# Taller shift operands, more filling products, the order of the first loads, and which PSUM banks an expert's two products take

## Chip, cores and metric

One Trainium2 chip, all of its 8 NeuronCores. Each core computes 2 of the 16 batches with weights that it loads whole; the cores don't talk to each other. The time is that of the slowest core on the device, in microseconds (us), as the median of several runs.

## What is computed

Two layers of a transformer block over x (16 batches, 128 tokens, width 128). Each layer adds a cross-attention with 16 heads of width 8 and then a mixture of 8 experts of which 2 count:

```python
x = x + _L0_xcond_ref(_layernorm(x), ctx, ctx, tau, delta, ...)      # attention
x = x + _L0_ffn_ref(_layernorm(x), Wg, W1, b1, W2, b2)                # experts, relu
x = x + _L1_xcond_ref(_layernorm(x), ctx, ctx, tau, delta, ...)
x = x + _L1_ffn_ref(_layernorm(x), Wg, bg, W1, b1, W2, b2)            # experts, gelu
# attention
scores = scores * tau + delta                 # tau per batch, delta per key
a = softmax(scores / sqrt(8)); out = einsum(a, v) @ Wo.T + bo
# experts: h = act(x @ W1[e] + b1[e]); y = h @ W2[e]; out = sum over e of gate[e] * (y + b2[e])
```

All experts are computed for all tokens; the gate is zero for the six that don't count.

## The kernel before, in words

**Names.** A core's two batches are b = 0 and 1, the layers 0 and 1, the experts e = 0 to 7. Everything is float32, and each float32 product shows in the profile as two passes. TensorE works through a list written out by hand, ORDER (L73), whose entries are pieces `kind:layer,batch,...`. `run` (L312) turns a piece into products. ScalarE, VectorE and GpSimd have their own written-out lists of calls (L536, L773, L301). There is no scheduler: each engine runs its list in order and stops where a semaphore isn't there yet.

**Attention.** `xT1` turns the normalised x, `q` makes the queries of two of four head groups (a half), `key0` and `key1` the keys. The keys get a row that carries delta, laid down by the `shift` product: an operand `shifts_sb` of 2 rows times 256 columns (L323). `rows` (L327) spreads bias rows over the partitions in the same way. `A` are the first scores (L371), whose maxima VectorE takes (`maximum`, L645); `mT` turns the maxima, VectorE adds them to the queries (`queries_with_maxima`), and `B` are the scores again, less their maxima (L386). ScalarE takes the exponential, `PV` weighs the values, `pT` and `oT` turn, `wo` projects, and VectorE adds to x (`add_to_stream`, L684). Before `A`, `keys` (L581) and `queries` (L633) on VectorE, and the other half of the queries on ScalarE, bring the products from PSUM to SBUF.

**Experts.** `xT2` turns the second normalised x, `lg` makes the router's logits, and the router is a chain of 13 (layer 0) or 16 (layer 1) small operations on VectorE (`router`, L689), which in layer 1 wait for an exponential on GpSimd (L290); `gT` and `gb` add the experts' second biases. For each expert there are two halves of first products, `H:layer,b,e,half`, each of two 128x128 products (L432), which ScalarE takes out with bias and activation (`hidden_units`, L524), and two halves of second products, `Y`, summed in one bank (L439), which VectorE weighs and adds to x (`weigh`, L759). A piece in this text is one `H` or one `Y`.

**Banks.** PSUM has 8 banks; batch 0 uses 4 to 7, batch 1 uses 0 to 3. `banks_of` (L98) says which bank a piece takes, and TensorE waits before a piece until the reader of that bank's last content is done. Before, the halves of first products take the first and second bank of the batch's four in turn, and the sums of even and odd experts the third and fourth.

**Filling.** `fill` pieces are bf16 products of zeros (128x256, L319) that nobody reads. They stand where TensorE would wait.

**Loads.** SyncE issues x of batch 0, then the second part of `early` (x of batch 1, tau, the attention biases; 74.5 KB), then `ident_q` (identity and layer 0's query weights, 128 KB), the other attention weights, and the experts. ScalarE issues `ctx_w` (context and key weights) and `shifts`.

**Start on VectorE and GpSimd.** VectorE takes the statistics of a batch, GpSimd the inverse deviation (`inverse_deviation`, L286), VectorE normalises (L616). `query_biases` (L763) makes tau times the scale and the query biases.

Of the kernel before, what the change touches and what calls it, by code (L numbers as in the profile page):

```python
# [10 lines left out]
ACT = mybir.ActivationFunctionType  # L11
# [3 lines left out]
P = 128  # L15
# [58 lines left out]
fill:15,7,0 shift:0 key0:0,0 xT1:0,0 key0:0,1 q:0,0,0 q:0,0,1 key0:1,0 xT1:0,1 A:0,0 key0:1,1 q:0,1,1 value:0 rows:0 fill:4,0,1  # L74
mT:0,0,0 mT:0,0,1 q:0,1,0 fill:3,2,2 B:0,0,0 B:0,0,1 A:0,1 PV:0,0,0 PV:0,0,1 PV:0,0,2 pT:0,0,0 pT:0,0,1 PV:0,0,3 fill:2,5,3
pT:0,0,2 pT:0,0,3 value:1 fill:2,2,4 mT:0,1,0 mT:0,1,1 oT:0,0 key1:0 fill:2,7,5 wo:0,0 key1:1 key1:2 key1:3 B:0,1,0 B:0,1,1
xT2:0,0 fill:7,4,6 lg:0,0 H:0,0,0,0 PV:0,1,0 PV:0,1,1 H:0,0,0,1 PV:0,1,2 PV:0,1,3 pT:0,1,0 pT:0,1,1 H:0,0,1,0 pT:0,1,2 pT:0,1,3
H:0,0,1,1 Y:0,0,0,0 oT:0,1 H:0,0,2,0 Y:0,0,0,1 wo:0,1 H:0,0,2,1 Y:0,0,1,0 H:0,0,3,0 Y:0,0,1,1 H:0,0,3,1 Y:0,0,2,0 xT2:0,1
H:0,0,4,0 Y:0,0,2,1 lg:0,1 H:0,0,4,1 Y:0,0,3,0 H:0,0,5,0 Y:0,0,3,1 H:0,0,5,1 Y:0,0,4,0 H:0,0,6,0 Y:0,0,4,1 gT:0,0 H:0,0,6,1
H:0,1,0,0 gb:0,0 H:0,0,7,0 Y:0,0,5,0 H:0,0,7,1 Y:0,0,5,1 Y:0,0,6,0 Y:0,0,6,1 Y:0,0,7,0 Y:0,0,7,1 H:0,1,0,1 H:0,1,1,0 Y:0,1,0,0  # L80
H:0,1,1,1 Y:0,1,0,1 xT1:1,0 H:0,1,2,0 Y:0,1,1,0 q:1,0,0 q:1,0,1 H:0,1,2,1 H:0,1,3,0 Y:0,1,1,1 A:1,0 H:0,1,3,1 H:0,1,4,0
Y:0,1,2,0 Y:0,1,2,1 H:0,1,4,1 Y:0,1,3,0 mT:1,0,0 mT:1,0,1 H:0,1,5,0 H:0,1,5,1 B:1,0,0 B:1,0,1 H:0,1,6,0 H:0,1,6,1 Y:0,1,3,1
PV:1,0,0 PV:1,0,1 Y:0,1,4,0 PV:1,0,2 PV:1,0,3 pT:1,0,0 pT:1,0,1 gT:0,1 pT:1,0,2 Y:0,1,4,1 pT:1,0,3 Y:0,1,5,0 H:0,1,7,0 oT:1,0
H:0,1,7,1 gb:0,1 wo:1,0 Y:0,1,5,1 Y:0,1,6,0 Y:0,1,6,1 Y:0,1,7,0 Y:0,1,7,1 xT2:1,0 lg:1,0 H:1,0,0,0 H:1,0,0,1 H:1,0,1,0 Y:1,0,0,0
xT1:1,1 H:1,0,1,1 Y:1,0,0,1 q:1,1,0 q:1,1,1 H:1,0,2,0 H:1,0,2,1 Y:1,0,1,0 A:1,1 H:1,0,3,0 H:1,0,3,1 Y:1,0,1,1 Y:1,0,2,0
# [12 lines left out]
def banks_of(piece):  # L98
# [53 lines left out]
def build(nc, early, ctx_w, ident_q, shifts, late, b2, attn_w, experts, out):  # L152
    stack = ExitStack()
    with stack:
# [101 lines left out]
        def y_of(layer, b, e):  # L256
            return bank[first_bank(b) + 2 + e % 2][:, 0:P]
# [613 lines left out]
```

## Time and profile before

| | us |
|---|---|
| median of 3 runs | 110.33 (109.74 to 110.44) |
| the profiled execution | 109.71 |
| its span, slowest core | 107.9 |
| spans of the 8 cores | 106.4 to 107.9 |
| TensorE busy | 102.8 (95% of the span) |
| ScalarE busy | 61.2 (57%) |
| VectorE busy | 60.2 (56%) |
| GpSimd busy | 11.3 (10%) |

The profiled execution's own time holds 1.8 us more than its span: what lies before the first and after the last instruction. Loads run until about 32 us, at 320 to 345 GB/s. Durations of products overlap, so that the length of a piece is read from the chain, where each entry counts only until the next. The granted clock in the cores' view is a mean; at the start the level is read from how long a pass takes.

### The profile page before, as it was taken

What the parts mean: (1) busy time and instruction counts of PE and PEld (TensorE: products, weight loads), DVE (VectorE), ACT (ScalarE), POOL (GpSimd) and SP (SyncE); (2) the same over time, 40 slices, a digit from 0 to 9 for tenths busy, and PEclk for the clock granted to TensorE, in tenths of its full rate; (3) what the DMA queues carried; (4) which work ended last, traced back from release to release, by engine and by line L of the source; (5) the groups of instructions that cost most, each with busy time, mean ns of one, the idle gap of its engine ahead of it and who ended that gap; (6) DMA issues with size and microseconds to landing.
All of it is one profiled execution on the core that took longest, in us unless ns stands there. A gap on an engine that the chain in (4) does not pass through costs nothing.

```text
span 107.9 us, 2868 instructions; the slowest of 8 cores (106.4 to 107.9 us)
## 1 busy us (share of the span) xinstructions
PE 102.8 (95%) x1077; PEld 92.0 (85%) x1077; DVE 60.2 (56%) x212; ACT 61.2 (57%) x181; POOL 11.3 (10%) x21
## 2 busy tenths in 40 slices
PE   6998999999999999999999998999999999999991
PEld 4597867587799999999998896899986999999990
DVE  5755693977856472544752377784913467712321
ACT  2335047304966777277458941784499646777650
POOL 8810000002002000020000002800000024100000
PEclk9999999999999999999999999999999999999999
DMA  2789999999982000000000000000000000000000
GB/s 56 156 254 323 339 316 325 302 332 345 339 292 106 3 0 0 6 0 0 0 0 6 0 0 6 0 3 0 6 0 0 0 0 9 24 0 0 0 6 24
DMA packets 3489, 9.66 MB, mean 89 GB/s; under 512 B 394, under 2 KB 1298, under 8 KB 3476
## 3 DMA queue, kind: packets, MB, share of 16 engines
q1 hardware_dynamic: 3328, 9.27, 27.4%
q8 instruction: 9, 0.15, 0.6%
q10 hardware_dynamic: 148, 0.20, 0.5%
q14 instruction: 4, 0.03, 0.1%
HBM read 9.34 MB, written 0.13 MB: 88 GB/s over the span
## 4 chain that ended last, share of the span: by engine, by line
PE 92%; DVE 2%; ACT 2%; issue 1%
PE bank L432 28%; PE bank L439 26%; PE bank L319 6%; PE bank L386 4%; PE bank L360 4%; PE bank L395 4%; PE bank L371 3%; PE bank L401 3%; PE bank L333 2%; PE bank L379 2%; PE bank L340 2%; ACT probs L500 1%; PE bank L354 1%; PE bank L323 1%; PE bank L409 1%
## 5 line engine op out<-in xcount | busy, mean ns | idle before, releaser
L524 ACT ACTIVATE hidden<-bank,late_sb 128x128 f32<-128x128 f32 x128 | 39.2, 366 | 21.3 <-PE bank L432 21.0
L432 PE MATMUL bank<-xt,w_sb 128*128 128x128 f32 x256 | 38.5, 279 | 0.3 <-ACT hidden L524 0.3
L439 PE MATMUL bank<-w_sb,hidden 128*128 128x128 f32 x256 | 37.2, 277 | 0.1
L432 PEld LDWEIGHTS bank<-xt,w_sb 128*128 128x128 f32 x256 | 32.9, 192 | 1.0 <-ACT hidden L524 0.5
L439 PEld LDWEIGHTS bank<-w_sb,hidden 128*128 128x128 f32 x256 | 32.7, 192 | 0.6 <-DVE early_sb L759 0.2
L759 DVE SCALAR_TENSOR_TENSOR early_sb<-bank,gates,early_sb 128x128 f32<-128x128 f32 x32 | 11.2, 349 | 19.2 <-PE bank L439 18.8
L645 DVE TENSOR_REDUCE max_cols<-bank 128x4 f32<-128x512 f32 x16 | 10.1, 685 | 4.9 <-PE bank L371 4.9
L286 POOL TENSOR_TENSOR rstd<-var_eps,minus_half 128x1 f32<-128x1 f32 x8 | 4.4, 549 | 77.9 <-DVE var_eps L612 77.8
L500 ACT ACTIVATE probs<-bank 128x512 f32<-128x512 f32 x16 | 8.4, 602 | 5.4 <-PE bank L386 5.4
L319 PE MATMUL bank<-warm 128*128 128x256 bf16 x41 | 7.5, 327 | 1.1 <-DVE warm L770 1.1
L319 PEld LDWEIGHTS bank<-warm 128*128 128x128 bf16 x41 | 4.7, 120 | 2.7 <-DVE warm L770 1.1
L395 PE MATMUL bank<-probs,v_sb 128*32 128x128 f32 x128 | 5.4, 280 | 0.1
L360 PE MATMUL bank<-xt,spread_sb 128*128 128x128 f32 x32 | 5.3, 313 | 0.0
L371 PE MATMUL bank<-k_tile,q_tile 32*128 32x128 f32 x128 | 4.7, 282 | 0.5 <-DVE q_tile L633 0.5
L486 ACT ACTIVATE q_tile<-bank,q_bias,tau_sc 128x128 f32<-128x128 f32 x8 | 3.2, 454 | 3.3 <-PE bank L360 3.3
L360 PEld LDWEIGHTS bank<-xt,spread_sb 128*128 128x128 f32 x32 | 4.8, 227 | 0.1
L371 PEld LDWEIGHTS bank<-k_tile,q_tile 32*128 32x128 f32 x128 | 4.0, 186 | 0.9 <-issue 0.7
L386 PE MATMUL bank<-q_max,k_tile 32*128 32x128 f32 x128 | 4.7, 283 | 0.0
L386 PEld LDWEIGHTS bank<-q_max,k_tile 32*128 32x128 f32 x128 | 4.0, 186 | 0.8 <-issue 0.6
L633 DVE TENSOR_SCALAR q_tile<-bank,tau_sc,q_bias 128x128 f32<-128x128 f32 x8 | 2.9, 405 | 2.8 <-PE bank L360 2.8
L658 DVE COPY heads_t<-bank 128x128 f32<-128x128 f32 x12 | 3.2, 288 | 1.8 <-PE bank L395 1.8
L395 PEld LDWEIGHTS bank<-probs,v_sb 128*32 128x32 f32 x128 | 2.9, 108 | 1.4 <-ACT probs L500 0.3
(87 smaller groups left out, 97.2 us busy)
## 6 DMA issues: line engine op xcount, KB each, us to landing
w_sb<-experts SPq DMA_DIRECT2D x16, 512.0 KB, 14.4
attn_w_sb<-attn_w SPq DMA_DIRECT2D x1, 384.0 KB, 6.2
ctx_sb<-ctx_w ACTq DMA_DIRECT2D x1, 192.0 KB, 3.0
ident_sb<-ident_q SPq DMA_DIRECT2D x1, 128.0 KB, 4.3
out<-early_sb SPq DMA_DIRECT2D x2, 64.0 KB, 1.6
late_sb<-late SPq DMA_DIRECT2D x1, 76.0 KB, 6.2
early_sb<-early SPq DMA_DIRECT2D x1, 74.5 KB, 3.1
early_sb<-early SPq DMA_DIRECT2D x1, 64.0 KB, 2.7
```

The lines of the kernel that those rows point to most:

```text
L286: pool.tensor_tensor(rstd[:, at], var_eps[:, at], minus_half[:, at], ALU.pow).then_inc(rstd_ready[b], 1)
L319: pe.matmul(bank[piece[2]][:, 0:T], warm[:, 0:P], warm[:, :], start=True, stop=True)
L360: last = pe.matmul(bank_of(piece)[:, columns(n)], spread_unit(layer, "q", 2 * half + n), xt[:, b, :], start=True, stop=True)
L371: last = pe.matmul(bank[first_bank(b) + u][:, columns(j)], q_tile[quadrant(u), b, j, :], k_tile[quadrant(u), layer, b, j, :], start=True, ...
L386: last = pe.matmul(bank[first_bank(b) + u][:, columns(j)], k_tile[quadrant(u), layer, b, j, :], q_max[quadrant(u), b, j, :], start=True, s ...
L395: last = pe.matmul(bank_of(piece)[quadrant(j), 0:P], v_sb[:, layer, b, HG * j + u, :], probs[:, b, u, columns(j)], start=True, stop=True)
L432: last = pe.matmul(bank_of(piece)[:, columns(n)], w_sb[:, layer, e, columns(2 * half + n)], xt2[:, b, :], start=True, stop=True)
L439: last = pe.matmul(y_of(layer, b, e), hidden_of(layer, b, e)[:, c, :], w_sb[:, layer, e, FF + c * P:FF + (c + 1) * P], start=c == 0, stop= ...
L500: act.activation(probs[:, b, u, :], bank[n][:, :], ACT.Exp).then_inc(reading(("B", layer, b, 0), n), 1)
L524: ins = act.activation(hidden_of(layer, b, e)[:, c, :], bank_of(piece)[:, columns(n)], (ACT.Relu, ACT.Gelu)[layer], bias=late_sb[:, C_B1 + ...
L645: dve.tensor_reduce(max_cols[:, b, :, at], bank[n][:, :].rearrange("p (j s) -> p j s", s=P), AX.X, ALU.max, negate=True)\
L759: dve.scalar_tensor_tensor(out=X[:, b, :], in0=y_of(layer, b, e), scalar=gates[:, b, e:e + 1], in1=X[:, b, :], op0=ALU.mult, op1=ALU.add). ...
```

## The change

1. `shifts_sb` has 128 rows instead of 2. GpSimd clears it as its first work, and ScalarE's load of the two real rows waits for that. The `shift` and `rows` products then run over 128 rows.
2. The first filling has 17 products instead of 15; in all there are 46 instead of 41: 1 more ahead of `A`, 6 instead of 4 and 7 instead of 3 between `A` and `B` of the first batch, 2 instead of 6 in the dense part.
3. `ident_q` is loaded ahead of the second part of `early`, and `query_biases` waits for the latter.
4. Halves of first products take three banks in turn, `(2e + half) mod 3`; the sums of all experts take the batch's fourth; `gT` moves from the fourth to the third.
5. The three lists are written in another order, in which the two halves of an expert's sum mostly stand together.

```diff
-fill:15,7,0 shift:0 key0:0,0 xT1:0,0 key0:0,1 q:0,0,0 q:0,0,1 key0:1,0 xT1:0,1 A:0,0 key0:1,1 q:0,1,1 value:0 rows:0 fill:4,0,1
+fill:17,7,0 shift:0 key0:0,0 xT1:0,0 key0:0,1 q:0,0,0 q:0,0,1 key0:1,0 key0:1,1 xT1:0,1 fill:1,1,1 A:0,0 q:0,1,1 value:0 rows:0
...
-    if kind in ("q", "mT", "PV", "H"):
+    if kind == "H":
+        return (first + (2 * at[2] + at[3]) % 3,)
+    if kind in ("q", "mT", "PV"):
         return (first + at[-1] + (kind == "q"),)
...
     if kind == "Y":
-        return () if at[3] else (first + 2 + at[2] % 2,)
-    return (first + {"xT1": 0, "oT": 1, "wo": 2, "xT2": 3, "lg": 2, "gT": 3, "gb": 2}[kind],)
+        return () if at[3] else (first + 3,)
+    return (first + {"xT1": 0, "oT": 1, "wo": 2, "xT2": 3, "lg": 2, "gT": 2, "gb": 2}[kind],)
...
-        shifts_sb, shift_tile = sb("shifts_sb", [2, N_SHIFTS]), sb("shift_tile", [P, T])
+        shifts_sb, shift_tile = sb("shifts_sb", [P, N_SHIFTS]), sb("shift_tile", [P, T])
...
         def y_of(layer, b, e):
-            return bank[first_bank(b) + 2 + e % 2][:, 0:P]
+            return bank[first_bank(b) + 3][:, 0:P]
...
             sp.dma_start(early_sb[:, 0:P], early[:, 0:P]).then_inc(in_first, 16)
+            sp.dma_start(ident_sb[:, :], ident_q).then_inc(in_ident, 16)
             sp.dma_start(early_sb[:, P:N_EARLY], early[:, P:N_EARLY]).then_inc(in_early, 16)
-            sp.dma_start(ident_sb[:, :], ident_q).then_inc(in_ident, 16)
...
+            pool.memset(shifts_sb[:, :], 0.0).then_inc(shift_zeros, 1)
             pool.memset(b2_sb[:, :, :], 0.0).then_inc(gate_zeros, 1)
...
-            act.dma_start(shifts_sb[:, :], shifts).then_inc(in_shifts, 16)
+            act.wait_ge(shift_zeros, 1)
+            act.dma_start(shifts_sb[0:2, :], shifts).then_inc(in_shifts, 16)
...
             def query_biases():
+                dve.wait_ge(in_early, 16)
```

**TensorE at the start.** Before, from its first product to the first scores (`warm` is the filling, `shifts_sb` the shift product, `ctx_sb,spread_sb` the keys, `xt,spread_sb` the queries, `k_tile,q_tile` the scores):

```order
L319 MATMUL bank<-warm 128x256 x15
L323 MATMUL bank<-shifts_sb 128x256
L333 MATMUL bank<-ctx_sb,spread_sb 128x128 x2
L354 MATMUL bank<-ident_sb,xn 128x128
L333 MATMUL bank<-ctx_sb,spread_sb 128x128 x2
L360 MATMUL bank<-xt,spread_sb 128x128 x4
L333 MATMUL bank<-ctx_sb,spread_sb 128x128 x2
L354 MATMUL bank<-ident_sb,xn 128x128
L371 MATMUL bank<-k_tile,q_tile 128x128 x16
```

and now:

```order
L322 MATMUL bank<-warm 128x256 x17
L326 MATMUL bank<-shifts_sb 128x256
L336 MATMUL bank<-ctx_sb,spread_sb 128x128 x2
L357 MATMUL bank<-ident_sb,xn 128x128
L336 MATMUL bank<-ctx_sb,spread_sb 128x128 x2
L363 MATMUL bank<-xt,spread_sb 128x128 x4
L336 MATMUL bank<-ctx_sb,spread_sb 128x128 x4
L357 MATMUL bank<-ident_sb,xn 128x128
L322 MATMUL bank<-warm 128x256
L374 MATMUL bank<-k_tile,q_tile 128x128 x16
```

The second key piece of batch 1 and a filling now stand ahead of the scores, the first filling is two longer, and line numbers are 3 higher.

**VectorE at the start.** Before, from the first statistics to the keys and maxima of the first batch:

```order
L604 BN_STATS stats<-early_sb 128x6
L608 BN_AGGR mv<-stats 128x2
L612 TENSOR_SCALAR var_eps<-mv 128x1
L604 BN_STATS stats<-early_sb 128x6
L608 BN_AGGR mv<-stats 128x2
L612 TENSOR_SCALAR var_eps<-mv 128x1
L764 TENSOR_SCALAR tau_sc<-early_sb 128x2
L766 SCALAR_TENSOR_TENSOR q_bias<-early_sb,tau_sc 128x8 x2
L616 TENSOR_SCALAR xn<-early_sb,mv,rstd 128x128 x2
L581 SCALAR_TENSOR_TENSOR k_tile<-bank,early_sb,shift_tile 128x128 x4
L633 TENSOR_SCALAR q_tile<-bank,tau_sc,q_bias 128x128 x2
```

and now:

```order
L608 BN_STATS stats<-early_sb 128x6
L612 BN_AGGR mv<-stats 128x2
L616 TENSOR_SCALAR var_eps<-mv 128x1
L620 TENSOR_SCALAR xn<-early_sb,mv,rstd 128x128
L769 TENSOR_SCALAR tau_sc<-early_sb 128x2
L771 SCALAR_TENSOR_TENSOR q_bias<-early_sb,tau_sc 128x8 x2
L608 BN_STATS stats<-early_sb 128x6
L612 BN_AGGR mv<-stats 128x2
L616 TENSOR_SCALAR var_eps<-mv 128x1
L585 SCALAR_TENSOR_TENSOR k_tile<-bank,early_sb,shift_tile 128x128 x2
L620 TENSOR_SCALAR xn<-early_sb,mv,rstd 128x128
L585 SCALAR_TENSOR_TENSOR k_tile<-bank,early_sb,shift_tile 128x128 x2
```

Batch 0's normalisation has come ahead of everything that needs the second part of `early`; the statistics of batch 1 stand behind the query biases, and that batch's normalisation between the keys of batch 0.

**TensorE at the end, with bank numbers.** Before, the last expert pieces of batch 1 (`xt2,w_sb` are first products, `w_sb,hidden` second ones):

```order
L419 MATMUL bank3<-ident_sb,gates 128x128
L439 MATMUL bank2<-w_sb,hidden 128x128 x2
L432 MATMUL bank0<-xt2,w_sb 128x128 x2
L439 MATMUL bank3<-w_sb,hidden 128x128 x2
L432 MATMUL bank1<-xt2,w_sb 128x128 x2
L424 MATMUL bank2<-b2_sb,gates_t 128x128
L439 MATMUL bank3<-w_sb,hidden 128x128 x2
L432 MATMUL bank0<-xt2,w_sb 128x128 x2
L439 MATMUL bank2<-w_sb,hidden 128x128 x2
L432 MATMUL bank1<-xt2,w_sb 128x128 x2
L439 MATMUL bank2<-w_sb,hidden 128x128 x2
L439 MATMUL bank3<-w_sb,hidden 128x128 x4
```

and now:

```order
L442 MATMUL bank3<-w_sb,hidden 128x128 x4
L422 MATMUL bank2<-ident_sb,gates 128x128
L435 MATMUL bank1<-xt2,w_sb 128x128 x2
L442 MATMUL bank3<-w_sb,hidden 128x128 x2
L427 MATMUL bank2<-b2_sb,gates_t 128x128
L442 MATMUL bank3<-w_sb,hidden 128x128 x2
L435 MATMUL bank2<-xt2,w_sb 128x128 x2
L435 MATMUL bank0<-xt2,w_sb 128x128 x2
L442 MATMUL bank3<-w_sb,hidden 128x128 x8
```

First products went to banks 0 and 1 and sums to 2 and 3; now first products take 0, 1 and 2 and every sum bank 3. Before, the last two experts' sums were in banks 2 and 3; now both are in bank 3, one behind the other.

## Rows read from the trace of the kernel before

**Rows 1.** Spans and granted clock of two of the eight cores.
```profile
core 0: 107.9 us, clock 1.000
...
core 5: 106.4 us, clock 1.000
```

**Rows 2.** The page: busy time (share of the span) and instructions of each engine.
```profile
PE 102.8 (95%) x1077; PEld 92.0 (85%) x1077; DVE 60.2 (56%) x212; ACT 61.2 (57%) x181; POOL 11.3 (10%) x21
```

**Rows 3.** Chain that ended last, core 0, start: start us, us, what.
```profile
1.06 3.38 PE bank L319 x15
4.44 1.15 PE bank L323 x2
...
7.81 1.71 PE bank L360 x8
9.54 0.74 DVE q_tile L633 x2
...
10.53 1.17 PE bank L371 x32
```

**Rows 4.** The same chain of core 5, start.
```profile
7.12 1.09 PE bank L360 x8
...
9.22 1.17 PE bank L371 x32
```

**Rows 5.** The same chain of core 3, start.
```profile
10.83 1.17 PE bank L371 x32
```

**Rows 6.** DMA issues by load, core 0: KB each, us from issue to landing.
```profile
ident_sb<-ident_q SPq DMA_DIRECT2D x1, 128.0 KB, 4.3
...
early_sb<-early SPq DMA_DIRECT2D x1, 74.5 KB, 3.1
```

**Rows 7.** Timeline of SyncE's queue, core 0: start us, us, what.
```profile
1.65 0.42 SPq L266 DMA_DIRECT2D ident_sb<-ident_q  x1
```

**Rows 8.** The same landing on core 3.
```profile
ident_sb<-ident_q SPq DMA_DIRECT2D x1, 128.0 KB, 5.0
```

**Rows 9.** Timeline of VectorE, core 0, 4 to 7.5 us: start us, us, what.
```profile
4.35 0.29 DVE L604 BATCH_NORM_STATS2 stats<-early_sb 128x6 f32<-128x128 f32 x1 [0.19 <-DMA early_sb<-early]
...
5.16 0.36 DVE L766 SCALAR_TENSOR_TENSOR q_bias<-early_sb,tau_sc 128x8 f32<-128x8 f32 x2
5.44 0.62 DVE L616 TENSOR_SCALAR xn<-early_sb,mv,rstd 128x128 f32<-128x128 f32 x2
6.78 0.61 DVE L581 SCALAR_TENSOR_TENSOR k_tile<-bank,early_sb,shift_tile 128x128 f32<-128x128 f32 x2 [0.72 <-PE bank L333]
```

**Rows 10.** Timeline of GpSimd, core 0.
```profile
3.04 0.95 POOL L298 MEMSET spread_sb<- 128x1024 f32 x1
...
68.25 1.70 POOL L290 TENSOR_TENSOR expd<-euler,shifted 128x8 f32<-128x8 f32 x1
```

**Rows 11.** The chain of core 0 from 27 us to the end.
```profile
27.08 0.55 PE bank L432 x4
...
42.75 2.23 PE bank L439 x20
...
56.09 1.10 PE bank L386 x32
...
63.63 0.34 PE bank L409 x2
...
67.39 0.56 PE bank L432 x4
67.98 0.64 ACT hidden L524 x2
...
83.29 0.55 PE bank L319 x5
...
104.08 1.44 PE bank L439 x12
105.55 0.35 DVE early_sb L759
```

More of the change, by code:

```diff
@@ L78 @@
[L78 to L82, printed above, removed]
@@ L92 @@
+Y:1,1,5,1 H:1,1,7,0 H:1,1,7,1 Y:1,1,6,0 Y:1,1,6,1 Y:1,1,7,0 Y:1,1,7,1
 """
@@ L773, in _ @@
             dve.wait_ge(in_first, 16)
-            statistics(0, 0, 0); aggregate(0, 0, 0); guard_variance(0, 0, 0); statistics(0, 0, 1); aggregate(0, 0, 1)
-            guard_variance(0, 0, 1); query_biases(); normalise(0, 0, 0); normalise(0, 0, 1); keys(0, 0); keys(0, 1); keys(0, 2)
-            keys(0, 3); queries(0, 0); keys(1, 0); keys(1, 1); maximum(0, 0, 0); maximum(0, 0, 1); maximum(0, 0, 2)
-            maximum(0, 0, 3); queries(0, 1); keys(1, 2); queries_with_maxima(0, 0, 0); queries_with_maxima(0, 0, 1); keys(1, 3)
@@ L804, in _ @@
-            router(6, 1, 1); router(7, 1, 1); weigh(1, 0, 7); router(8, 1, 1); router(9, 1, 1); router(10, 1, 1); router(11, 1, 1)
-            router(12, 1, 1); router(13, 1, 1); router(14, 1, 1); router(15, 1, 1); weigh(1, 1, 0); weigh(1, 1, 1); weigh(1, 1, 2)
-            weigh(1, 1, 3); turned_gates(1, 1); weigh(1, 1, 4); add_to_stream("gb", 1, 1); weigh(1, 1, 5); weigh(1, 1, 6)
-            weigh(1, 1, 7)
+            statistics(0, 0, 0); aggregate(0, 0, 0); guard_variance(0, 0, 0); normalise(0, 0, 0); query_biases()
@@ new lines, in _ @@
+            statistics(0, 0, 1); aggregate(0, 0, 1); guard_variance(0, 0, 1); keys(0, 0); keys(0, 1); normalise(0, 0, 1); keys(0, 2)
+            keys(0, 3); queries(0, 0); keys(1, 0); keys(1, 2); keys(1, 1); keys(1, 3); maximum(0, 0, 0); maximum(0, 0, 1)
+            maximum(0, 0, 2); maximum(0, 0, 3); queries(0, 1); add_attention_bias(0, 0); queries_with_maxima(0, 0, 0)
+            queries_with_maxima(0, 0, 1); add_attention_bias(0, 1); maximum(0, 1, 0); heads(0, 0, 0); heads(0, 0, 1)
+            maximum(0, 1, 1); heads(0, 0, 2); maximum(0, 1, 2); maximum(0, 1, 3); denominators(0, 0); softmax_end(0, 0)
@@ new lines, in _ @@
+            aggregate(1, 1, 0); guard_variance(1, 1, 0); weigh(0, 1, 7); statistics(1, 0, 1); normalise(1, 1, 0); aggregate(1, 0, 1)
+            guard_variance(1, 0, 1); normalise(1, 0, 1); router(0, 1, 0); add_attention_bias(1, 1); router(1, 1, 0); router(2, 1, 0)
+            router(3, 1, 0); router(4, 1, 0); router(5, 1, 0); router(6, 1, 0); router(7, 1, 0); router(8, 1, 0); queries(1, 1)
+            router(9, 1, 0); router(10, 1, 0); router(11, 1, 0); router(12, 1, 0); router(13, 1, 0); router(14, 1, 0)
@@ new lines, in _ @@
+            router(15, 1, 0); weigh(1, 0, 0); maximum(1, 1, 0); maximum(1, 1, 1); maximum(1, 1, 2); maximum(1, 1, 3); weigh(1, 0, 1)
+            queries_with_maxima(1, 1, 0); queries_with_maxima(1, 1, 1); weigh(1, 0, 2); weigh(1, 0, 3); heads(1, 1, 0)
+            heads(1, 1, 1); heads(1, 1, 2); denominators(1, 1); softmax_end(1, 1); weigh(1, 0, 4); turned_heads(1, 1)
+            turned_gates(1, 0); add_to_stream("wo", 1, 1); add_to_stream("gb", 1, 0); statistics(1, 1, 1); aggregate(1, 1, 1)
```

106 lines of the change are left out of this document (52 added, 54 removed).

## The prediction

> **What bounds the kernel now.** I read the cores first, then the page, then the chain that ended last from its start, then the timeline of the start and the landings. The eight cores end within 1.5 us of each other, and the page gives PE 95% of the span [rows 1, 2]: the kernel is one long queue of products on TensorE, and it gets shorter only where TensorE waits, works slowly, or does filling. (The fillings are the products on `warm`, 41 of them.)
>
> The chain of core 0 shows three stretches [rows 3]. Up to about 9.5 us the products run at half pace: 15 fillings of 256 columns take 3.38 us, 0.225 each, while in the dense part five take 0.55, 0.11 each [rows 11]; the eight passes of the first queries take 1.71 us, where core 5 needs 1.09 [rows 3, 4]. So core 5 was at the upper of the clock's two levels (2.4 GHz) when core 0 was still at the lower (1.2). From 10.53 us (the first scores, L371) to about 27 us the first batch's attention runs as one chain through TensorE, VectorE and ScalarE, with fillings in its gaps. From 27 us on TensorE is dense: a piece of two products takes 0.446 us, since 20 passes take 2.23 (each of these products shows as two passes) [rows 11].
>
> What the start costs is read between cores. Core 5 begins the first scores at 9.22 us and has a span of 106.4; core 0 begins them at 10.53 and has 107.9 [rows 1, 3, 4]. 1.31 us at the scores are 1.5 at the end, and on both cores the rest of the span is 97.2 to 97.4 us. A microsecond won ahead of the first scores is a microsecond of the result; the slowest start here is core 3's, 10.83 [rows 5].
>
> **Full-height shift products and more fillings at the start.** Before, the 15 fillings are followed by the shift product, whose operands fill 2 of 128 rows: 1.15 us of work on 2 rows [rows 3]. On core 0 the clock was still at the lower level in the queries, up to 9.5 us, though TensorE had been busy since 1.06; on core 5 it was up at 7.1. My reading: work on 2 rows doesn't count fully as activity, and by chance of timing core 5 had risen before it came. With zeros in the other 126 rows and 17 fillings, TensorE is busy at full height from 1.06 us on, so I expect every core at the upper level by about 7 us. Two fillings more cost 0.45 us at the lower level: they end at 4.9 instead of 4.44. For core 0 this is then: shift product to 5.9, first key piece to 6.8, transpose, second key piece to 7.4, queries at the pace of core 5 or better (0.9 to 1.09) to 8.4. The half pace cost core 0 some 1.3 us against core 5, and TensorE would be ready for the first scores at 9.4 to 9.5, behind two more key pieces at 0.45, a transpose and a filling.
>
> The trace shows no full-height product of 256 columns in this type at the lower level. The nearest rows are the 2-row one, 1.15, and at the bottom four passes of 128 columns in 0.85 or less on the same core, half of its queries' 1.71 [rows 3]. I take 1.0; between these ends it moves nothing, since VectorE is later.
>
> **Order of the first loads.** The identity with the query weights goes ahead of the second part of `early`, which holds tau, the biases and x of batch 1. On core 0 that part landed ahead of the statistics that wait for it, 4.35, and the identity at 1.65+4.3 = 5.95; on core 3, with the same issue, at 1.65+5.0 = 6.65 [rows 6 to 9]. The bytes of both stay the same, so I let `early` land where the identity did: 5.95 and 6.65. It is needed by `query_biases`, which stands in VectorE's queue ahead of all else but batch 0's normalisation. From the landing VectorE has (core 0's rows): the statistics and variance of batch 1, the scale and the query biases 1.17 in all (4.35 to 5.16+0.36; the same work in another order now), two keys 0.61, a normalisation 0.31, two keys 0.61, query tiles 0.74, and 0.25 to the first product of the scores: 3.7 us [rows 3, 9]. Scores start at 5.95+3.7 = 9.65 (before 10.53) on core 0 and at 10.35 (before 10.83) on core 3 [rows 3, 5]. VectorE, not TensorE's 9.5, sets it. So of the 1.3 us that the clock could give, 0.5 to 0.9 remain; I take **-0.6**, nearer to the slowest core, which sets the time. Bounds: 0, if `early` lands 0.6 later still; -1.6, if it lands at 5.0.
>
> The memset of the shift rows on GpSimd, 128x648, costs 0.6 (a 128x1024 one takes 0.95 [rows 10]), and all behind it on that queue, the first `rstd` among it, moves by as much. The normalisation that waits for that `rstd` started at 5.44 behind other work [rows 9] and now starts there behind it, ahead of the transpose at 6.8: nothing. The shift rows' load waits for the memset, is issued at about 1.4 instead of 1.17, and is wanted at 4.9: nothing.
>
> From the first scores to the second products of attention the chain is the same but for one key of 0.3 us taken out of VectorE's way and an addition of 0.25 put in; seven fillings stand there now, 0.77, and end when the query tiles do. From there to 27 us the order is unchanged. I count 0.
>
> **The banks in the dense part.** Halves of first products now take three banks in turn, so a half no longer waits for the bias and activation of the half but one before it; sums of second products all take one. After each expert's sum TensorE must wait until VectorE has weighed it: 0.03 from the product's end (104.08+1.44) to VectorE, 0.35, and about as much as the first back, 0.42 in all [rows 11]. The order puts two first halves, 0.9 us, between one sum and the next, so 0.47 is spare at all but two or three of 32 turns. Where it isn't, and the rest:
> - The end. The last two sums stand next to each other, before in two banks (1.44 us for three pieces without a stop [rows 11]), now in one: **+0.42**.
> - The layer change. From the second products of attention at 56.09 to the first product of layer 1 at 67.39 pass 11.3 us [rows 11]. By count of the order these hold 9.9 of work: 13 expert pieces at 0.446, the second products 1.3 and the value products 1.5 (each with some 0.2 for the change of form), seven transposes at 0.11, three short products 0.56. So 1.4 are waits, and 0.68 follow at 67.98 behind the activation: 2.05. Now ten pieces stand there, 8.6 us of work. The attention output ends 7.5 us after the second products' start; from its end to the first product of layer 1 before went 3.42 (63.97 to 67.39), of which I take 0.3 for a transpose queued behind sum products. First product at 10.65: again 2.05 of waits. **0**, between -0.7 and +0.6.
> - Scores of layer 1, batch 1: VectorE makes the query tiles behind nine steps of the router, which wait for GpSimd's 1.70 us exponential [rows 10]. On the same count (0.2 a step) the query tiles are ready at 14.65, and TensorE at 14.4: **+0.4** with the issue.
> - Fillings in the dense part: six (0.66) become two (0.22): **-0.44** [rows 11].
> - Small waits. From 27.08 to the last product's end pass 78.4 us [rows 11]. I count 74.2 of work in them: 128 pieces at 0.446 make 57.1, the attention of three rounds and the small products 17.1. Without the 2.05 and the fillings 1.5 are left, spread over some fifteen places behind activations, head copies and normalisations. With a third bank and products paired I leave 0.45: **-1.1**, an estimate between 0 and -1.5.
>
> Sum of the dense part: 0.42+0+0.4-0.44-1.1 = **-0.7**.
>
> **The sum.** The profiled execution took 109.71 us, with a span of 107.9 and 1.8 around it. 109.71-0.6-0.7 = 108.4. The median of the three runs is 110.33, 0.6 above. A late rise of the clock is part of that scatter and should go, so I put the median of the changed kernel 0.4 above its profiled time: **108.8 us**. A difference under 1% (109.23 to 111.43) can't be told from none.
>
> **The rivals.**
> 1. *The new cover for the clock is wasted.* `early` lands late enough that the scores don't start sooner, and only the dense part gains: 110.33-0.7 = 109.6, no change by the bound. For: VectorE's queue at the start is in order, and 3.7 us hang on that landing. Against: landings in the trace grow with the bytes ahead, and those are equal. Chance 0.24.
> 2. *All of it comes.* `early` lands at about 5.0 and the scores start near 9.0, the layer change loses nothing: -1.4 at the start, -1.4 in the dense part: 107.5. For: core 5 had 9.22 even with its late loads. Chance 0.18.
> 3. *The one bank for sums stops TensorE.* Place: the four routers, on VectorE. The weighing of a sum stands behind 13 to 16 small steps of about 0.2 us, in layer 1 with the 1.70 us wait inside. For batch 1 of layer 1 sixteen steps of 0.2 and the exponential put the end of the first weighing about 5 us after the router's product, and eleven expert pieces and that product itself, 5.0 us, stand ahead of the next sum on the bank. The margin is nil there. If each of the four routers stops TensorE for two pieces, 0.9, that is +3.6: 112.4. It decides the sign from 2.6 us of such waits on. For: no second bank takes up a late weighing any more. Against: before, VectorE is busy 56% of the span. Chance 0.08.
> 4. *A lower clock from denser work.* The row: core 0 is at the upper level through the dense part, 1.000 over the span [rows 1], with all eight cores at work. One tenth of 78 us at the lower level would cost 3.9 us: 112.7. The Trainium skill, "TensorE: Matmul & The Clock Gate", Part 1, warns that a die with three busy cores is held at 13/16 of the clock. The trace bears that out on no core. Chance 0.02.
>
> **How the numbers follow.** The forecast has 0.48 with a range of its own from 108.1 to 109.6, nine tenths of it faster by over 1%. Faster: 0.43+0.18, less a little for a median near the bound = 0.59. Same: 0.24+0.05 and what was taken off = 0.32. Slower: 0.09. The range reaches down to rival 2 (107.5, less 0.2) and up over rival 1 with a dense part that gives nothing and scatter, 110.7.
>
> **What would show it.** Right: in the start of every core the first queries take 0.9 to 1.1 us, not 1.7; scores start at 9.5 to 10.5, released by VectorE's query tiles; a wait of 0.4 on the weighing in the last microseconds; the layer change about as long as before. Wrong: scores still after 10.5, or clearly before 9.3; idle time of TensorE ended by the weighing inside the dense part, over 0.5 us in all; first queries still at 1.7.

## The result, and the profile after

The changed kernel took 111.45 us (110.34 to 113.71, 20 runs) against 110.34 us (109.74 to 111.47, 20 runs) of the kernel before: a ratio of 1.0096, with a 95% interval from 1.0072 to 1.0121. It is slower by 1%, where the prediction had 108.8 us and faster. The profiled execution took 111.03 us, with a span of 109.2.

The cores' view of the changed kernel, three of the eight (span, then mean granted clock):

```profile
core 0: 107.0 us, clock 1.000
...
core 3: 108.2 us, clock 0.984
core 4: 109.2 us, clock 0.984
```

Core 0 is 0.9 us shorter than it was [rows 1]. All seven others show a mean clock of 0.979 to 0.984, and they are the long ones, 108.2 to 109.2 us. Both dies (cores 0 to 3, 4 to 7) look alike in this. The page tells where in the span it lies, by slices of 2.73 us (busy tenths, then granted clock in tenths):

```profile
PE   6989999899999999999999994999999999999981
...
PEclk9999999999999999999999999599999999999999
```

The 25th slice (65.5 to 68.3 us) has TensorE busy at 4 tenths, and the next has a clock of 5 tenths. This is the change from layer 0 to layer 1. There the chain of core 4, the slowest, reads (start us, us, what):

```profile
64.41 1.07 PE bank L442 x8
...
66.19 0.31 DVE xn L620
...
66.63 0.31 PE bank L357
...
66.97 0.29 ACT xt L514
...
67.34 0.36 PE bank L418 x2
67.70 0.56 PE bank L435 x4
68.26 0.21 PE bank L357
68.48 1.71 PE bank L435 x8
70.19 1.59 PE bank L363 x8
```

The same work in the chain of core 0, whose clock stayed up:

```profile
67.12 0.55 PE bank L435 x4
67.67 0.11 PE bank L357
67.78 0.89 PE bank L435 x8
68.67 0.89 PE bank L363 x8
```

TensorE ends the last sum of layer 0, batch 1 and has nothing until VectorE has weighed it, taken the statistics and normalised; after a transpose of 0.31 it waits again, for ScalarE's copy. Both cores stop like this. Then the first piece still goes at the full pace (0.56 for four passes, on both), and after it core 4 drops to half: the transpose 0.21 for 0.11, eight passes 1.71 for 0.89, the next eight 1.59 for 0.89. Together 3.51 for 1.89, 1.6 us lost, after which the pace is full again. The windows view of core 4 and of core 0 shows it as the granted clock (us, busy time and instructions of each engine, PEclk, DMA share, GB/s). Core 4:

```profile
59.00:69.00 10.00, 8.33 (x84) 7.14 (x84) 6.28 (x26) 5.25 (x17) 1.57 (x3) 0.96 0.00 0
69.00:72.00 3.00, 3.00 (x18) 3.00 (x18) 0.87 (x5) 1.85 (x7) 1.17 (x1) 0.58 0.03 8
```

and core 0:

```profile
59.00:69.00 10.00, 8.34 (x79) 7.35 (x77) 6.36 (x27) 5.37 (x18) 2.16 (x3) 1.00 0.01 2
69.00:72.00 3.00, 3.00 (x51) 2.76 (x49) 2.02 (x12) 1.96 (x7) 0.59 (x1) 1.00 0.01 3
```

From 59 to 69 us TensorE is busy 8.33 us on core 4 and 8.34 on core 0, but in the three microseconds from 69, busy throughout on both, core 4 gets 18 instructions done and core 0 gets 51 (of which some are the first, short products of the scores, which core 4 hasn't come to yet). The granted clock says why: 0.58 against 1.00, most of the stretch at the lower of its two levels (1.2 GHz). The waits of TensorE on core 4 (us in total, times, longest) name what it stood still for:

```profile
PE bank L357 <- DVE xn L620: 1.2, 1, 1.2
...
PE bank L442 <- DVE early_sb L763: 0.4, 1, 0.4
PE bank L418 <- ACT xt L514: 0.4, 1, 0.4
```

The first and the last are the layer change, the one on L442 is the end, and those left out are the start (0.3 for a key tile, and what lies ahead of the first filling). Nothing here stands behind a router.

The kernel before stands still at the layer change too, but for half as long. Its core 0, by the same two views:

```profile
59.00:69.00 10.00, 9.24 (x92) 7.89 (x85) 6.73 (x28) 5.54 (x17) 1.81 (x3) 1.00 0.01 2
```

```profile
PE bank L415 <- issue: 0.4, 1, 0.4
...
PE bank L432 <- ACT hidden L524: 0.3, 1, 0.3
```

From 59 to 69 us TensorE stood still for 0.76 us before and for 1.66 now.

The profile is one execution. Over all 20 runs of the changed kernel, 67 of the 160 core spans have a mean clock of 0.994 or more, with a median span of 107.1 us; 88 lie near 0.984, with 108.8; 5 have lost about twice as much, with 110.1. So a fall costs 1.7 us of a core's span and comes on 93 of 160; with eight cores nearly every run has one, and the slowest core is the time. (Ratios with their intervals compare only runs in which neither die is over 1% longer than the other and which lie within 1.5% of the fastest run of their kernel, so they drop some runs with falls; medians are over all runs, and counts of cores leave out only the four runs in which some cores ran at a mean clock below 0.86.)

The start went otherwise. The chain of core 4 up to the first scores (L374):

```profile
1.65 4.73 DMA early_sb<-early
...
7.51 0.62 DVE k_tile L585 x2
...
8.17 0.71 PE bank L363 x4
...
10.00 1.01 PE bank L374 x25
```

The second part of `early` lands at 6.38 (on core 0 at 6.07), VectorE is behind it with the statistics, biases and keys, and the scores begin 3.6 us after the landing. They begin at 9.26 to 10.00 on the eight cores, where it was 9.22 to 10.83 [rows 3 to 5]. The slowest start is 0.8 us earlier. On cores 0, 1, 2 and 4 the chain to the scores runs through that landing and VectorE; on the other four, which begin at 9.26 to 9.47, it runs through TensorE's own products.

The end, same core:

```profile
104.39 0.91 PE bank L442 x8
...
105.33 0.36 DVE early_sb L763
...
105.73 1.17 PE bank L442 x8
```

The stop between the last two sums is 0.43 (104.39+0.91 to 105.73), and the second of them takes 1.17 where the first takes 0.91. Four pieces take 2.51 from 104.39 on; three took 1.44 without a stop [rows 11], so four would take 1.89, and the end is 0.6 longer.

Span less the start of the first scores takes the start out of the account. It was 97.1 to 97.4 us; on core 0 after, without a fall, it is 97.3, and on the cores with one 98.9 to 99.5. From the scores on, the changed kernel gained nothing even where the clock stayed up. On core 0 the first batch's attention, from the scores to the first expert product, is 0.37 shorter (9.70 to 25.88, where it was 10.53 to 27.08 [rows 3, 11]), and the rest is as much longer.

### The profile page after: what moved, and what is told of

It reads as the page before. It is cut to its first block, busy times and chain, and to the rows that moved or that the text cites. A ratio compares the mean times of both kernels' runs of the same rounds, so it can differ in the third digit from the quotient of the medians.

```text
span 109.2 us, 2879 instructions; the slowest of 8 cores (107.0 to 109.2 us)
## 1 busy us (share of the span) xinstructions
PE 102.8 (94%) x1082; PEld 93.2 (85%) x1082; DVE 60.9 (56%) x212; ACT 59.1 (54%) x181; POOL 11.9 (11%) x22
## 4 chain that ended last, share of the span: by engine, by line
PE 86%; DMA 4%; DVE 3%; ACT 2%; issue 1%; SPq 1%
PE bank L435 28%; PE bank L442 27%; DMA early_sb<-early 4%; PE bank L389 4%; PE bank L363 4%; PE bank L398 4%; PE bank L322 3%; PE bank L374 3%; PE bank L404 2%; PE bank L382 2%; PE bank L343 2%; ACT probs L504 1%; PE bank L357 1%; PE bank L412 1%; DVE early_sb L763 1%
## 5 line engine op out<-in xcount | busy, mean ns | idle before, releaser
L528 ACT ACTIVATE hidden<-bank,late_sb 128x128 f32<-128x128 f32 x128 | 37.3, 370 | 21.3 <-PE bank L435 21.1
L435 PE MATMUL bank<-xt,w_sb 128*128 128x128 f32 x256 | 37.2, 283 | 0.0
L442 PE MATMUL bank<-w_sb,hidden 128*128 128x128 f32 x256 | 35.8, 277 | 0.4 <-DVE early_sb L763 0.4
L442 PEld LDWEIGHTS bank<-w_sb,hidden 128*128 128x128 f32 x256 | 32.0, 192 | 1.0 <-DVE early_sb L763 0.6
L322 PE MATMUL bank<-warm 128*128 128x256 bf16 x46 | 8.4, 327 | 1.6 <-DVE warm L775 1.1
L322 PEld LDWEIGHTS bank<-warm 128*128 128x128 bf16 x46 | 5.2, 117 | 2.7 <-DVE warm L775 1.1
L374 PE MATMUL bank<-k_tile,q_tile 32*128 32x128 f32 x128 | 4.6, 279 | 0.0
L374 PEld LDWEIGHTS bank<-k_tile,q_tile 32*128 32x128 f32 x128 | 4.0, 186 | 0.5 <-issue 0.3
L620 DVE TENSOR_SCALAR xn<-early_sb,mv,rstd 128x128 f32<-128x128 f32 x8 | 2.8, 346 | 2.6 <-POOL rstd L288 2.4
```

The source lines that it names most:

```text
L322: pe.matmul(bank[piece[2]][:, 0:T], warm[:, 0:P], warm[:, :], start=True, stop=True)
L374: last = pe.matmul(bank[first_bank(b) + u][:, columns(j)], q_tile[quadrant(u), b, j, :], k_tile[quadrant(u), layer, b, j, :], start=True, ...
L435: last = pe.matmul(bank_of(piece)[:, columns(n)], w_sb[:, layer, e, columns(2 * half + n)], xt2[:, b, :], start=True, stop=True)
L442: last = pe.matmul(y_of(layer, b, e), hidden_of(layer, b, e)[:, c, :], w_sb[:, layer, e, FF + c * P:FF + (c + 1) * P], start=c == 0, stop= ...
L528: ins = act.activation(hidden_of(layer, b, e)[:, c, :], bank_of(piece)[:, columns(n)], (ACT.Relu, ACT.Gelu)[layer], bias=late_sb[:, C_B1 + ...
```

## Experiments

My theory: the loss is the fall of the clock at the layer change, brought about by TensorE standing still there, in one piece, for longer than before; the new start is a gain. Rivals: the new banks and order cost time as such; the fall comes from something else in the dense part; the start is the loss. In what follows a core is said to have fallen when its mean clock is under 0.994 (a fall gives 0.984).

The kernel before falls too, now and then: 24 of 648 core spans, in the runs made beside those of the experiments. One more fall is in its profile, on core 7, whose mean clock is 0.984. Its waits and its granted clock show where:

```profile
PE bank L354 <- DMA ident_sb<-ident_q: 1.1, 1, 1.1
```

```profile
7.00:10.50 3.50, 3.50 (x21) 3.04 (x19) 2.08 (x7) 1.47 (x7) 0.00 (x0) 0.52 0.85 224
```

This core was already at the full pace (four passes of its keys took 0.71 us, on core 4 1.22) when it stood still for 1.1 us, until 6.61, for the identity's load. Half a microsecond after its products began again the clock fell, for 3.4 us. So the same thing was in the trace of the kernel before, at the start and not at the layer change, where this core kept 1.00.

### 1. Filling in the two stops

```diff
-xT2:1,0 lg:1,0
+fill:9,4,8 xT2:1,0 fill:3,4,9 lg:1,0
```

> The changed kernel with 9 filling products put between the last sum of layer 0 and the turning of batch 0's stream for layer 1, and 3 between that and the router's product. Theory (the clock falls because TensorE stands still at the layer change; each fall costs 1.5 to 1.7 us of the core's span): no fall, granted clock of every core above 0.99, slowest span 107.0 to 107.8, time about 109.3, 0.985 to 0.993 of before. Rival (the clock falls from the density of the work or at a fixed time after the start, whatever stands in the gap): clock stays at 0.984 on most cores, time 111.3 or more, since the fillings can only add.

109.57 us against 109.92, ratio 0.9971 (0.9933 to 1.0009), and no core fell in 80. The clock did what the theory said; the ratio is above the 0.985 to 0.993 that I had expected. The chain of core 4:

```profile
66.00 0.30 PE bank L357
66.30 0.33 PE bank L322 x3
...
66.71 0.36 PE bank L418 x2
...
67.73 0.89 PE bank L435 x8
68.62 0.89 PE bank L363 x8
```

The fillings do nothing for the wait itself, since VectorE and ScalarE end when they end. Only the pace after it is different, and 1.25% is back (1.0096 less 0.9971), about 1.4 us. Twelve products that nobody reads make the changed kernel faster, which no account in waits alone can show.

### 2. and 3. Each half of the change alone

The start of the changed kernel with the banks, order and lists of the kernel before from the first router on, and the other way round.

```diff
 # start_only: banks_of, y_of and all after lg:0,0 as before
 # dense_only: all up to lg:0,0 as before, banks_of, y_of and the rest as after
```

> The start of the changed kernel (tall shift operand, 17 fillings, order of first loads, order up to the first router product) with the banks and the order of before behind it. Theory: first scores at 9.4 to 10.0 on the slowest cores instead of 10.5 to 10.8, no fall of the clock later, slowest span about 107.2, time 109.5, 0.99 of before. Rival (the start brings the fall with it, because the clock has been up from earlier on): clock 0.984 on most cores and about 111.

> The start of before with the banks and order of the changed kernel behind the first router product. Theory: the fall at the layer change is there on most cores (clock 0.984 or less), and the dense part without it is 0.4 longer: 112.2 to 112.6, 1.018 to 1.022 of before. Rival (start and fall belong together): no fall, about 110.7, 1.004 of before.

The start alone: 109.20 against 109.92, 0 of 80 cores fell, scores at 9.15 to 10.19. Its ratio, 0.9984 (0.9926 to 1.0042), includes no change; it goes by few runs of the kernel before, and the medians stand at 0.993. The dense part alone: 113.18, ratio 1.0188 (1.0066 to 1.0309), and 19 of 32 cores fell, 5 of them with twice the loss (its profile has one such core, with one fall at the start, from 7 to 10.6 us, and one at the layer change). So the loss is in the dense part, and the start is no loss. That it is worse than both together fits its start: in its profile five cores have the scores at 10.28 to 10.53, the slow start of the kernel before.

### 4. The same fillings over 2 rows

```diff
-pe.matmul(bank[piece[2]][:, 0:T], warm[:, 0:P], warm[:, :], ...)
+rows = 2 if piece[3] in (8, 9) else P
+pe.matmul(bank[piece[2]][:, 0:T], warm[0:rows, 0:P], warm[0:rows, :], ...)
```

> As the run with 9 and 3 fillings at the layer change, but those 12 products read 2 of 128 rows and are otherwise as long. Theory, if it is activity in the array that holds the clock, which a 2-row product hardly gives: the clock falls as in the changed kernel, 0.984 on most cores, about 111.4. Rival, if it is enough that TensorE's queue has a product running: as with full-height fillings, no fall, about 109.3.

111.07 us is the median of four runs, the highest 125.2. In the other three 11 of 24 cores fell, 3 of them in the profiled one. TensorE is as busy in this stretch as in experiment 1, and the clock falls all the same. A product over 2 of 128 rows doesn't do what a full-height one does. 11 of 24 isn't told apart from the 93 of 160 without fillings.

### 5. and 6. The tall shift operand alone, and the new start without it

```diff
 # tall_only, on the kernel before:
-shifts_sb = sb("shifts_sb", [2, N_SHIFTS])     fill:15,7,0
+shifts_sb = sb("shifts_sb", [P, N_SHIFTS])     fill:17,7,0   # and the memset, and the load's wait
 # start_short, on start_only: both products over shifts_sb[0:2, ...]
```

> Before with the 128-row shift operand (its memset and the waiting load) and 17 fillings at the start, everything else as before. Theory (a 2-row product lets the clock rise late, a full-height one doesn't): the eight passes of the first queries take 0.9 to 1.1 us on every core, instead of 1.7 on most; the first scores start at 9.2 to 9.8 on all cores; slowest span 107.2, time about 109.3, 0.994 of before. Rival (what moved the start is the order of the loads and lists): queries still 1.7 on most cores, scores at 10.5 to 10.8, 0.998 to 1.004.

> The start of the changed kernel in front of before's dense part, but the shift and rows products read 2 rows again. Theory: the first queries take 1.7 us again on most cores, so first scores at 10.4 to 10.9 where they were 9.4 to 10.1 with full height; 1.000 to 1.004 of before. Rival (two fillings more and the new order are enough for the clock): queries 1.1 us on nearly all cores and about 109.2, 0.994.

Tall alone: 108.91 against 109.95, ratio 0.9917 (0.9894 to 0.9941). In the timeline, where durations overlap, every core has the first queries at 1.16 to 1.26 us (before, 1.16 to 2.07) and the scores at 8.78 to 9.43, and all spans are 106.3 to 106.8, a spread of 0.5 where it was 1.5. The chain of its core 0:

```profile
7.08 1.09 PE bank L361 x8
...
8.20 0.74 DVE q_tile L635 x2
...
9.18 1.17 PE bank L372 x32
```

The new start over 2 rows: 110.43, ratio 1.0049 (1.0016 to 1.0082), with three of eight cores, not most, at scores from 10.65 to 11.18 and their queries at 1.59 to 1.90 in the timeline. The slowest start of its profile is core 3's:

```profile
5.01 1.22 PE bank L324 x2
6.23 1.15 PE bank L334 x4
...
8.45 1.69 PE bank L361 x8
...
11.25 0.76 PE bank L372 x18
```

All up to 10.14 is at half pace, with TensorE on the chain throughout: eight passes of queries take 1.69, on core 0 above 1.09. Experiments 2 and 6 differ in nothing but the operand's height, 109.20 against 110.43 us: the height makes the difference, and the full-height operand takes the chance out of the start.

### 7. `early` ahead of the identity

```diff
-sp.dma_start(ident_sb...)
 sp.dma_start(early_sb[:, P:N_EARLY]...)
+sp.dma_start(ident_sb...)
```

On the start-only kernel of experiment 2.

> The same with full height, and the second part of early loaded ahead of the identity again. Theory (VectorE's queue behind the landing of that part sets the first scores, 3.7 to 3.8 us after it): it lands near 4.3, scores start when TensorE is ready, 9.2 to 9.5, with little spread; time 0.3 to 0.6 below the kernel with the identity first, about 108.8. Rival (the identity, now landing at 6.0 to 6.6, holds the first transpose and with it the queries): scores at 9.6 to 10.1, no gain.

108.68 in four runs, ratio 0.9894 (0.9855 to 0.9933), scores at 9.15 to 9.73. Against 109.20 of the start-only kernel the swapped loads would have cost some 0.5 us. The slowest scores come 0.46 earlier, which fits, but the slowest spans of the two profiles are alike (107.2 and 107.1) and the intervals of the two ratios overlap. So 0.5 is the size on record, not clear of noise.

### 8. The last sum in another bank

```diff
-return () if at[3] else (first + 3,)
+return () if at[3] else (first + (1 if at[:3] == (1, 1, 7) else 3),)
```

On experiment 1's kernel; `y_of` likewise.

> The changed kernel with the 12 fillings at the layer change, and the very last expert's sum in a bank of its own, so that it needn't wait for the weighing of the sum before. Expected: no idle time between the last eight passes, the tail 0.4 to 0.7 us shorter than with the fillings alone, 108.9 to 109.2. If the single bank cost nothing at the end: no difference from 109.6.

109.25, ratio 0.9927 (0.9889 to 0.9965). Span less first scores is 96.6 to 96.9, where experiment 1's kernel has 97.3 to 97.7. Two of 80 cores fell here, with 108.3 and 108.6 us against a median of 106.3, though the twelve fillings were in place; they are in no profile. The end of core 5:

```profile
101.17 1.10 PE bank L435 x8
102.27 1.80 PE bank L442 x16
```

Sixteen passes run on without a stop in 1.80 us; with the stop they took 2.51 (104.39 to 106.90 above). The one bank cost 0.7 at the end.

### 9. and 10. The parts put together

The banks and order of the changed kernel with both mends (12 fillings, last sum in another bank), once behind the start of the kernel before with the tall operand, once behind the new start with `early` first.

> Before's start (its load order and lists) with the 128-row shift operand and 17 fillings, then the changed kernel's banks and order with the 12 fillings at the layer change and the last sum in a bank of its own. If the effects add (first scores at 8.8 to 9.5, the rest 96.6 to 96.9): slowest span 106.2, time 108.3, 0.985 of before, and below the kernel with the tall operand alone (108.9). Rival (the dense part of the changed kernel is no better than before's once mended): 108.9 or more.

> The changed kernel with three mendings: second part of early loaded ahead of the identity, 12 fillings at the layer change, last sum in a bank of its own. If the effects add (first scores at 9.1 to 9.7, the rest 96.6 to 96.9): slowest span 106.4, time 108.4, 0.986 of before. If the start of the changed kernel is worth nothing beyond the tall operand, it is no faster than the kernel with before's start, which is sent with it.

108.38, ratio 0.9855 (0.9818 to 0.9891), and 108.52, ratio 0.9878 (0.9846 to 0.9911). Spans of 105.9 to 106.5 and 105.8 to 106.6, and no fall in the 88 cores counted. Both beat the kernel before by over 1%, and the intervals overlap, so neither start is shown to be the better. Against experiment 5, which has the tall operand alone (0.9917), the mended dense part brings 0.4 to 0.6%.

### 11. to 14. Standing still for longer, or less, whatever the order

To see whether the stop makes the clock fall or the new banks and order do, experiment 5's kernel (banks and order of before) got a write of zeros on VectorE just ahead of the normalisation that the layer change waits for; then with the fillings too; then twice as long. The fourth takes the changed kernel and fills only part of the first stop.

```diff
 # h1_pause: pause_sb [P, 1024], i1_pause_double: [P, 2048]
-normalise(1, 1, 0)
+pause(); normalise(1, 1, 0)          # dve.memset(pause_sb[:, :], 0.0)
 # h2_pause_filled: h1 with fill:9,4 and fill:3,4
 # i2_fill_five, on the changed kernel:
+fill:5,4,8 xT2:1,0
```

> The kernel with the tall operand alone (before's banks and lists; 108.9 us, clock up on all cores in all runs) with a useless VectorE memset of 128x1024, 0.9 us, put ahead of the normalisation for layer 1's attention output of batch 0, so that TensorE stands still longer at the layer change. Theory (standing still there brings the fall; banks and order have no part in it): clock 0.984 on most cores, slowest span up by 0.9 for the pause and 1.5 to 1.7 for the fall, about 109.6, time 111.3. Rival (the new banks or order are needed for the fall): no fall, slowest span up by 0.9 alone, time about 109.8.

> The same with 9 fillings ahead of the transpose for the second norm of batch 0 in layer 1 and 3 behind it. Theory: no fall, so the pause alone is left: slowest span 108.0, time about 109.8, and the difference to the kernel without fillings is the price of the fall, 1.5 to 1.7. Rival: as without fillings.

> As the kernel with the pause, with a memset of 128x2048, 1.8 us, so that TensorE stands still for some 1.4 us ahead of the transpose and about 2.2 in the 10 us around the layer change. Theory (the time stood still decides, whatever the banks): the fall on at least half of the cores, as in the changed kernel, time about 112. Rival (the new banks or order have a part of their own): the fall on a tenth of the cores again, time about 111.

> The changed kernel with only 5 fillings ahead of the transpose and none behind it, so that about 0.6 us of standing still are left ahead of it and 0.4 behind, 1.1 in the 10 us around the change, a little less than with the single pause. Theory: the fall on a tenth of the cores or fewer, time about 109.7. Rival (banks and order have a part of their own): the fall on a third of the cores or more, time about 110.8.

The first missed. One microsecond of pause gave 110.82 against 110.13 (the ratio, 0.9990, 0.9942 to 1.0038, leaves out four of the six runs with a fall), and only 7 of 80 cores fell, not most; those seven had a median span of 109.3 against 107.3. Its waits show that it did not rebuild the stop:

```profile
PE bank L356 <- DVE xn L619: 0.5, 1, 0.5
...
PE bank L417 <- ACT xt L513: 0.4, 1, 0.4
```

0.5 us, where the changed kernel has 1.2: this order still has pieces to put there while VectorE pauses. With the fillings none of 80 fell (110.19, ratio 1.0001, 0.9975 to 1.0027). With the pause doubled the stop is

```profile
PE bank L356 <- DVE xn L619: 1.6, 1, 1.6
```

and 27 of 40 cores fell, 10 of them with twice the loss: 112.81, ratio 1.0232 (1.0207 to 1.0256), on banks and an order with which it fell on none of 80 without the pause. Cores' medians are 108.3, 109.8 and 110.9 with no, single and double loss. In its profile the double loss is one stretch at the lower level, of 6.8 us instead of 3.4 (core 1, 66.7 to 73.6), and not two. A single one is seen on its core 0, in twelve passes that are 1.34 us at the full pace:

```profile
68.33 3.00 PE bank L434 x12
```

The five fillings in the changed kernel gave 109.69, ratio 0.9931 (0.9902 to 0.9960), and no core fell in 32. Put in a row by how long TensorE stands still from 59 to 69 us, a stretch that holds the layer change (10 us less its busy time in the windows view, cores 0 and 4):

| kernel | banks, order | us still | cores that fell |
|---|---|---|---|
| 12 fillings (1) | after | 0.36 | 0 of 80 |
| 12 fillings (8 to 10) | after | 0.36 | 2 of 168 |
| pause, filled (12) | before | 0.43 | 0 of 80 |
| tall alone (5) | before | 0.75 | 0 of 80 |
| new start (2 and 7) | before | 0.75 | 0 of 112 |
| the kernel before | before | 0.76 | 24 of 648 |
| 5 fillings (14) | after | 1.12 | 0 of 32 |
| pause (11) | before | 1.30 | 7 of 80 |
| the changed kernel | after | 1.67 | 93 of 160 |
| dense part alone (3) | after | 1.67 | 19 of 32 |
| pause doubled (13) | before | 2.1 to 2.3 | 27 of 40 |

But for two rows, the order by time stood still is the order by falls, whichever banks and order a kernel has. The kernel before stands out, and its one profiled fall lies at the start, outside this stretch; its fallen cores are also only some 0.5 us longer than the others (108.0 against 107.5), where a fall at the layer change costs 1.7. And experiment 8 has two falls that nothing here explains. The twelve fillings over 2 rows (4) are not in the table: with them TensorE stands still for only 0.17 us, and 11 of 24 cores fell. All this holds between kernels. On one core the time stood still does not settle it: cores 0 and 4 of the changed kernel stood still equally long, and one fell.

## Why the prediction was wrong

**The step that failed is the layer change, put at 0.** It compared the sum of the waits there, 2.05 us before and 2.05 after, and priced nothing that could follow from them. Both halves of this failed.

*The waits.* Before, they were not 2.05 but 0.76, and they grew to 1.66: +0.9, outside the term's own bounds of -0.7 and +0.6. The 2.05 came from a count: 11.3 us less 9.9 of work, and 0.68 "behind the activation". The profile shows stops of 0.41 and 0.27 for these. The count of work was about a microsecond too short, and for most of the 0.68 TensorE was still at the next half of first products, while ScalarE took the one before.

*Where they stand.* Before, core 0's chain went there like this:

```profile
65.35 1.16 PE bank L439 x8
66.51 0.11 PE bank L354
66.62 0.41 issue
```

A sum of 1.16 us stood between the last weighing and the transpose, and the longest stop was 0.41. Now that sum is done earlier, and TensorE has two stops close behind each other, 1.2 and 0.4. The clock falls on most cores after that, for 1.7 us. Experiments 1, 13 and 14 show this cause. The prediction priced a lower clock only as a result of denser work (rival 4), not of a stop, though the cores' view of the kernel before had core 7 at 0.984, and its trace the fall behind the wait for the identity.

**The start, -0.6, was right, and most of its reasons.** The landing plus 3.7 us was forecast for the scores; on the four cores that follow the landing it was plus 3.6, released by a key tile of VectorE through the bank that the queries then take, not by the query tiles. The gain is 0.8 on the slowest core. Where the first queries run through, they take 1.08 to 1.09 on three cores and 1.34 on core 3, which was above the 0.9 to 1.1 forecast for every core. The reading that 2 rows don't count fully as activity is borne out by experiments 2 and 6 at the start and by 4 at the layer change. But not every slow start had that reason: core 7's queries, the slowest of all, were a fall behind a wait. The order of the loads was taken as a given price; experiment 7 sizes it at some 0.5, not clear of noise. From the scores to the first expert product the prediction counted 0, and core 0 gained 0.37; no run shows by what.

**The end, +0.42, was 0.6 to 0.7** (0.62 against the rows of before, 0.71 in experiment 8). The stop was 0.43, as forecast. The products behind it take 1.17 for 0.91, which the term lacked.

**The +0.4 at the scores of layer 1, batch 1 did not come.** On core 0 they follow the expert sums without a wait (70.90, right behind eight passes of 0.89 from 70.01).

**Small waits, -1.1, were not there to be won.** From the first expert product to the end of the last, core 0 took (the first line before, the second now):

```profile
27.08:105.52 78.44, 77.64 (x810) 72.68 (x810) 41.18 (x156) 51.75 (x159) 6.05 (x7) 1.00 0.08 27
```

```profile
25.88:104.69 78.81, 76.69 (x807) 72.19 (x806) 41.76 (x156) 49.51 (x159) 6.04 (x7) 1.00 0.11 36
```

Before, TensorE stood still for 0.80 us in all of this, nearly all of it at the layer change. The prediction had counted 74.2 us of work and 0.66 of filling and taken the other 3.5 for waits. It was work: the profile has 77.64 busy. What came instead is 0.95 less busy time, 0.44 of it the fillings, as forecast, and some 0.5 that no run splits up, against 1.3 more of standing still, 0.9 at the layer change and 0.4 at the end. So the stretch became 0.4 longer, where the terms other than the scores of layer 1 had promised -1.1. (The ends of products are modelled in the profile, so that a very short wait can pass for busy time.) That the dense part came out 0.4 to 0.5 better than before once it was mended (experiments 8 to 10: 96.6 to 97.1 us from the scores on, on most cores) bears out the direction of the banks and order, not the size or the reason.

**The median.** It was put 0.4 above the profiled time and stands 0.42 above. Its reason, that late rises of the clock would go, holds for experiment 5, where the cores agree within 0.5. For the changed kernel the match is luck: its runs scatter with the number and the place of the cores that fell.

**The rivals.** Rival 1 did not come: the scores did start sooner. Rival 2 came for a start near 9 only with other loads than this change's. Rival 3, slower by a wait on the one bank, had the sign but not the mechanism: TensorE is stopped by a weighing once, at the very end, and never behind a router. Rival 4 had the lower clock, but from denser work: it came from a stop. Pieces of two products take 0.445 us wherever the clock is up, as before. The Trainium skill, "TensorE: Matmul & The Clock Gate", Part 1, would hold a die with three busy cores at 13/16; by that these would take 0.55, an estimate. No core here shows it.

Together: -0.8 at the start and 1.7 for the fall, with the rest at about 0, make +0.9 on a fallen core against the slowest core before. The profiled spans differ by 1.3 (109.2 against 107.9), and the medians by 1.1.

What stays open is why with one and the same stop some cores fall and others don't, and why some lose twice as much; the runs give shares, not a cause. The five such spans of the changed kernel are in no profile.

## What to carry to other kernels

When a change takes work out of a place where TensorE must wait anyway, read the waits there from the wait view rather than as what is left of a count, ask not only whether their sum grows but whether they now stand together, and look at the granted clock in the stretch behind: here stops of 1.2 and 0.4 us cost 1.7 us more, and twelve cheap full-height filling products bought that back. The time is the slowest of eight cores, so something that hits half of them hits every run. A product meant to keep the clock up did so here at full height and not at 2 rows; heights between were not tried.

## What the hardware showed that was not expected

The clock fell at stops that no view lists as more than 1.6 us. By the granted clock of the seven cores that fell in the changed kernel's profile it came between 0.2 us before and 1.4 us after the first product behind the second stop (on core 4 that product begins at 67.34 and the clock falls at 68.1), so most of the loss shows at lines that have nothing to do with its cause. It lasted 3.4 us each time, in which the work of 1.7 us was done (in experiment 13 also 6.8). In the wait views it doesn't appear at all: TensorE is busy, and only pieces that take double, or the granted clock of a short stretch, show it. The mean of a whole span hides it in the third digit, 0.984.

Fillings over 2 rows kept TensorE as busy as those over 128 by the profile, and the clock fell all the same (experiment 4). At the start a shift product over 2 rows left three of eight cores at half pace until about 10 us (experiment 6).
